# Six parts instead of four in a scatter, read-back and sum kernel, with a tail that is written out

### What does this kernel compute?

```python
h = tanh(edge_attr @ W1 + b1) @ W2 + b2          # 200000 x 64
msg = x[dst] * h
attn = exp(msg @ coef)                           # 200000 x 1
num = segment_sum(msg * attn, src, 12500)
den = segment_sum(attn, src, 12500)
out = layernorm(x + where(den > 0, num / den, num))
```

### What does the change do?

The steps are cut into six parts of 80, 104, 80, 56, 36 and 35 steps, whose regions hold 4, 5, 4, 3, 2 and 2 times 128 rows for each block. Read-back, picks and sums go by units of two blocks. A table (`UNITS`, `LOOPS`) places the units; the first unit of a part stands eight steps or a little more behind the end of that part, and the last 14 units of the fifth part stand behind the last step. The tail is straight-line code on all engines, in 28 groups of four or three blocks, finished in sets of 14, 7, 4 and 3 blocks; the scaling by the reciprocal deviation moves from ScalarE to VectorE, and the last two sets need no GpSimd. In a step VectorE makes the next step's one-hot of blocks (`make_hot`) right behind the slots. Of the lines taken out, the diff below shows the constants, ScalarE's scaling and the old place of `make_hot`; the others are in the kernel above.

```diff
-BODIES = (0, 13, 26, 39)
-PARTS = len(BODIES)
-CAP = (5, 5, 5, 4)
-FULL = (448, 448, 448, 320)
+STARTS = (0, 80, 184, 264, 320, 356)
+PARTS = len(STARTS)
+CAP = (4, 5, 4, 3, 2, 2)
+FULL = (304, 432, 304, 208, 112, 112)
+RINGS = (4, 6, 8, 8, 12)
+PICKS = (4, 3, 4, 5, 8)
+UNITS = {11: ((0, 4, 0, 16),), 22: ((0, 5, 0, 16),), 24: ((1, 6, 0, 16),), 32: ((1, 1, 0, 16),),
+         34: ((2, 9, 0, 16),), 39: ((2, 4, 0, 16),), 40: ((2, 4, 0, 10),),
+         41: ((3, 11, 0, 16),), 42: ((3, 11, 0, 16),), 43: ((3, 11, 0, 16),), 44: ((3, 11, 0, 16),),
+         45: ((3, 5, 0, 5), (4, 3, 11, 16)), 46: ((4, 11, 0, 16),), 47: ((4, 11, 0, 16),), 48: ((4, 10, 0, 14),)}
+AT_END = 14
+LOOPS = {2: (8, None, 0, ((1, 12),)), 12: (10, 0, 4, ((2, 9),)), 25: (7, 1, 6, ((3, 12),)), 35: (4, 2, 8, ((4, 20), (5, 20)))}
+LOOP_AT = (4, 6, 9, 0, 0)
...
+    SUBS = [(7 * g + a, n) for g in range(NF) for a, n in ((0, 4), (4, 3))]
+    FINISH = [(14 * f, 14, 4 * f + 3) for f in range(6)] + [(84, 7, 25), (91, 4, 26), (95, 3, 27)]
+    SHARED = 7
+    YR = 4
...
...
+            def still(i, steps=UNROLL):
+                places = [[] for _ in range(2 * UNROLL)]
+                for c, n, h0, h1 in UNITS.get(i, ()):
+                    for j in range(n):
+                        places[h0 + (2 * j + 1) * (h1 - h0) // (2 * n)].append((c, done[c] + j))
+                    done[c] += n
                 for u in range(steps):
+                    step(i * UNROLL + u, u, i, lambda: [put(still_unit(c, o)) for c, o in places[2 * u]])
+                    for c, o in places[2 * u + 1]:
+                        put(still_unit(c, o))
+                    if not places[2 * u] and not places[2 * u + 1] and waiting and waiting[0].c < PARTS - 1 and done[waiting[0].c] == NU:
+                        flush()
...
+            for o in range(NU - AT_END, NU):
+                put(still_unit(PARTS - 2, o))
+            while waiting:
+                flush()
...
+            def put(un):
+                if un.first:
                     for v in range(UNROLL):
+                        sp.wait_ge(scattered[v], 16 * J * len(range(v, STARTS[un.c + 1], UNROLL)))
+                if not isinstance(un.free, int) or un.free > 0:
+                    sp.wait_ge(sum_made, un.free)
+                C = CAP[un.c] * P
+                sp.dma_start(back0[un.c][:, un.v, :, :, :],
+                             rows_dram[bass.ds(un.b * C + PART[un.c], 2 * C), :].rearrange("(b p k) f -> p b k f", b=2, k=CAP[un.c])).then_inc(back0_in[un.v], 16)
...
+            for k, (b, n) in enumerate(SUBS):
+                if k >= TR:
+                    sp.wait_ge(sum_made, TAIL + k - TR + 1)
+                sp.dma_start(back1[:, k % TR, 0:n, :, :],
+                             rows_dram[PART[-1] + b * C:PART[-1] + (b + n) * C, :].rearrange("(b p k) f -> p b k f", b=n, k=CAP[-1])).then_inc(back1_in[k % TR], 16)
...
+                for f, (b, n, _) in enumerate(FINISH[:SHARED]):
+                    q = place(f)
+                    m = f + SHARED * again
+                    pool.wait_ge(den_ready, f + len(FINISH) * again + 1)
+                    if f >= YR or again:
+                        pool.wait_ge(out_done[q], 16 * outs_before(f, again))
+                    nc.gpsimd.tensor_tensor(y[q][:, 0:n, :], acc[:, b:b + n, 0:D], den[:, q, 0:n, :].to_broadcast([P, n, D]), ALU.mult).then_inc(y_scaled, 1)
                     pool.wait_ge(y_scaled, m + 1)
+                    nc.gpsimd.tensor_tensor(y[q][:, 0:n, :], y[q][:, 0:n, :], xres[:, b:b + n, :], ALU.add).then_inc(y_added, 1)
+                    pool.wait_ge(mean_ready, f + len(FINISH) * again + 1)
+                    nc.gpsimd.tensor_tensor(y[q][:, 0:n, :], y[q][:, 0:n, :], mean[:, q, 0:n, :].to_broadcast([P, n, D]), ALU.add).then_inc(y_centred, 1)
...
+            def sums(un):
+                pe.wait_ge(pick_ready, un.g + 1)
+                late(pe, sum_kept, un.g - 1)
+                for b in range(2):
+                    for k in range(CAP[un.c]):
+                        m = pe.matmul(psSums[un.half][:, b * ACC:(b + 1) * ACC], pick0[un.c][:, un.pick, b * CAP[un.c] + k, :],
+                                      back0[un.c][:, un.v, b, k, 0:ACC], start=(k == 0), stop=(k == CAP[un.c] - 1))
                 m.then_inc(sum_made, 1)
...
+            def tail():
+                for k in range(len(SUBS) + 1):
+                    if k < len(SUBS):
+                        b, n = SUBS[k]
+                        late(pe, turned_kept, k - len(psTail) + 1)
+                        pe.wait_ge(pick_ready, TAIL + k + 1)
+                        for j in range(n):
+                            for h in range(CAP[-1]):
+                                m = pe.matmul(psTail[k % len(psTail)][0:ACC, j * P:(j + 1) * P], back1[:, k % TR, j, h, 0:ACC],
+                                              pick1[:, k % TP, j * CAP[-1] + h, :], start=(h == 0), stop=(h == CAP[-1] - 1))
+                        m.then_inc(sum_made, 1)
+                    if k > 0:
+                        b, n = SUBS[k - 1]
+                        pe.wait_ge(turned_kept, k)
+                        late(pe, sums_ready, k - 2)
+                        for j in range(n):
+                            m = pe.transpose(psSums[(k - 1) % 2][:, j * ACC:(j + 1) * ACC], sumT[(k - 1) % 4][:, j * P:(j + 1) * P], ident[0:ACC, 0:ACC])
+                        m.then_inc(turned_back, 1)
...
-                act.wait_ge(rstd_ready, turn)
-                for k in range(FB):
-                    m = nc.scalar.mul(y[:, q, k, :], y[:, q, k, :], var[:, q, k, :])
-                m.then_inc(y_ready, 1)
...
+            def finish(f, again=0):
+                b, n, _ = FINISH[f]
+                q = place(f)
+                turn = f + len(FINISH) * again + 1
+                if f < SHARED:
+                    act.wait_ge(y_centred, f + SHARED * again + 1)
+                    for k in range(n):
+                        m = nc.scalar.activation(sq[:, k, :], y[q][:, k, :], ACT.Square, accum_out=var[:, q, k, :])
+                else:
+                    act.wait_ge(mean_ready, turn)
+                    for k in range(n):
+                        m = nc.scalar.activation(sq[:, k, :], y[q][:, k, :], ACT.Square, bias=mean[:, q, k, :], accum_out=var[:, q, k, :])
                 m.then_inc(y_squared, 1)
                 act.wait_ge(y_squared, turn)
-                act.wait_ge(rstd_ready, turn)
-                for k in range(FB):
-                    m = nc.scalar.mul(y[:, q, k, :], y[:, q, k, :], var[:, q, k, :])
-                m.then_inc(y_ready, 1)
+                nc.scalar.activation(var[:, q, 0:n, :], var[:, q, 0:n, :], ACT.Sqrt, scale=1.0 / D, bias=eps[:, 0:1]).then_inc(std_ready, 1)
...
+            def keep_turned(k):
+                b, n = SUBS[k]
+                act.wait_ge(sum_made, TAIL + k + 1)
+                late(act, turned_back, k - 3)
+                nc.scalar.copy(sumT[k % 4][:, 0:n * P], psTail[k % len(psTail)][0:ACC, 0:n * P]).then_inc(turned_kept, 1)
+            def finish_all(again):
+                k = 0
+                for f in range(len(FINISH)):
+                    while not again and k < min(len(SUBS), FINISH[f][2] + 7):
+                        keep_turned(k)
+                        k += 1
+                        if f > 0 and k == FINISH[f][2] + 5:
+                            send(f - 1, again)
+                    finish(f, again)
+                    if f > 0 and (again or FINISH[f][2] + 5 > len(SUBS)):
+                        send(f - 1, again)
+                send(len(FINISH) - 1, again)
...
                     nc.vector.tensor_reduce(slot[:, u, :], psRank[:, 0:J * NBK].rearrange("p (j b) -> p j b", j=J), AX.X, ALU.max).then_inc(slot_ready, 1)
+                    if real(s + 1) and not (isinstance(s, int) and s + 1 >= NG):
+                        make_hot(s + 1, u + 1)
                     if isinstance(s, int) and s == 1:
                         first_onehot(1)
                     if not isinstance(s, int) or s > 1:
...
-                if real(s + 1) and not (isinstance(s, int) and s + 1 >= NG):
-                    make_hot(s + 1, u + 1)
...
+            def keep(un):
+                if isinstance(un.g, int) and un.g == 0:
                     dve.wait_ge(acc_cleared, 1)
+                dve.wait_ge(sum_made, un.g + 1)
+                nc.vector.tensor_tensor(acc[:, bass.ds(un.b, 2), :], acc[:, bass.ds(un.b, 2), :],
+                                        psSums[un.half][:, 0:2 * ACC].rearrange("p (b f) -> p b f", b=2), ALU.add).then_inc(sum_kept, 1)
+            def put(un):
+                if len(waiting) > LAG:
+                    keep(waiting.pop(0))
+                waiting.append(un)
+                dve.wait_ge(back0_in[un.v], un.use * 16 + 16)
+                if isinstance(un.g, int) and un.g == 0:
                     dve.wait_ge(windows_checked, 1)
+                if not isinstance(un.unpicked, int) or un.unpicked > 0:
```

(196 more changed lines are left out.)

231 lines of the change are left out of this document (94 added, 137 removed).

### What does the profiler show before the change?

One profiled execution on the slowest core, in us unless ns is written; L12 is line 12 of the kernel. 1 busy time (PEld: TensorE's weight loads), 2 busy tenths in 40 slices (PEclk: granted clock), 3 DMA queues, 4 the chain that ended last, 5 costly groups with the idle time before them and its releaser, 6 DMA issues.

```text
span 2148.4 us, 55306 instructions
## 1 busy us (share of the span) xinstructions
PE 1804.5 (84%) x15578; PEld 1417.8 (66%) x15578; DVE 1394.5 (65%) x3611; ACT 984.9 (46%) x3874; POOL 1559.9 (73%) x1617
## 2 busy tenths in 40 slices
PE   6777787677799889889889888989987999999395
PEld 4555555455487777777667777777765778777395
DVE  5755555455577766766667667667755777777285
ACT  3654444444444444444444444444444444444066
POOL 3777777777777777777777777777777777777443
PEclk9998888988889989988899999999998999999698
DMA  6443333334544454454445444544444555553264
GB/s 180 120 108 97 97 91 92 102 92 130 143 130 137 121 130 129 126 128 122 115 128 128 132 128 121 131 129 126 122 113 114 139 130 139 131 136 99 64 161 100
DMA packets 288710, 261.31 MB, mean 122 GB/s; under 512 B 124380, under 2 KB 237743, under 8 KB 288635
## 3 DMA queue, kind: packets, MB, share of 16 engines
q1 hardware_dynamic: 221971, 199.20, 36.6%
q0 software_dynamic: 50048, 52.95, 7.6%
q10 hardware_dynamic: 16616, 8.27, 1.7%
HBM read 183.35 MB, written 76.88 MB: 121 GB/s over the span
## 4 chain that ended last, share of the span: by engine, by line
POOL 50%; PE 19%; issue 19%; DMA 6%; ACT 3%; DVE 2%; POOLq 1%; SPq 1%; DVEq 0%; ACTq 0%
POOL scattered_rows L553 49%; DMA scattered_rows<-rows,slot 5%; PE bank L741 4%; PE bank L717 3%; PE bank L654 3%; PE bank L664 2%; PE bank L671 1%; ACT rows L823 1%; PE bank L637 1%; PE bank L635 1%; PE bank L645 1%; PE bank L652 1%; PE bank L621 1%; DVE hot L1018 1%; DMA win<-in_x 1%
## 5 line engine op out<-in xcount | busy, mean ns | idle before, releaser
L553 POOL DMA_INDIRECT scattered_rows<-rows,slot x1564 | 1515.8, 969 | 503.5 <-issue 459.5
L1084 DVE TENSOR_REDUCE slot<-bank 128x4 uint32<-128x396 f32 x391 | 221.5, 566 | 501.2 <-DMA scattered_rows<-rows,slot 479.4
L840 ACT COPY edT<-bank 128x256 f32<-128x256 f32 x391 | 145.5, 372 | 606.1 <-PE bank L645 602.4
L717 PEld LDWEIGHTS bank<-back_all,index_f 128*128 128x128 f32 x2940 | 387.0, 200 | 47.5 <-issue 33.5
L823 ACT ACTIVATE rows<-rows 128x64 f32<-128x64 f32 x1564 | 411.9, 337 | 0.1
L717 PE MATMUL bank<-back_all,index_f 128*128 128x65 f32 x2940 | 378.4, 278 | 22.7 <-DVE acc L1131 22.7
L832 ACT COPY xg<-bank 128x256 f32<-128x256 f32 x391 | 145.7, 373 | 437.5 <-PE bank L664 424.0
L654 PE MATMUL bank<-W2d,h 128*128 128x128 f32 x1564 | 307.8, 324 | 0.0
L671 PE MATMUL bank<-edT,W1d 128*128 128x256 f32 x782 | 290.9, 456 | 2.8 <-ACT edT L840 2.8
L618 PE MATMUL bank<-hot,drop_own 128*128 128x396 bf16 x391 | 139.5, 357 | 159.1 <-DVE slot L1084 158.6
L1041 DVE TENSOR_TENSOR rows<-bank,xg 128x256 f32<-128x256 f32 x391 | 164.3, 420 | 151.3 <-ACT xg L832 147.8
(11 more groups left out here) (121 smaller groups left out, 2765.2 us busy)
## 6 DMA issues: line engine op xcount, KB each, us to landing
ed<-in_edge_attr SPq DMA_DIRECT2D x390, 128.0 KB
rel_all<-relative_dst SPq DMA_DIRECT2D x194, 256.0 KB
back_all<-scattered_rows SPq DMA_DIRECT2D x294, 165.0 KB
scattered_rows<-rows,slot POOLq DMA_INDIRECT x1564
scattered_rows<-zero SPq DMA_DIRECT2D x33, 396.0 KB, 4.5
index_i<-scattered_rows SPq DMA_DIRECT2D x98, 132.0 KB, 2.2
win<-in_x SPq DMA_DIRECT2D x391, 32.0 KB
scattered_rows<-zero ACTq DMA_DIRECT2D x7, 693.0 KB
```

Source lines behind the costliest of these rows:

```text
L553: nc.gpsimd.indirect_dma_start(out=rows_dram[:, :], out_offset=bass.IndirectOffsetOnAxis(ap=slot[:, v, j:j + 1], axis=0), in_=rows[:, v, j ...
L717: m = pe.matmul(psSums[u % 2][:, 0:ACC], pick0[:, u % PR, k, :], back0[:, u, k, 0:ACC], start=(k == 0), stop=(k == CAP[c] - 1))
L1084: nc.vector.tensor_reduce(slot[:, u, :], psRank[:, 0:J * NBK].rearrange("p (j b) -> p j b", j=J), AX.X, ALU.max).then_inc(slot_ready, 1)
```

### How long did it take before?

| | before |
|---|---|
| time, median of 3 | 2156.26 us (2155.07 to 2158.0) |
| profiled execution, its own time | 2150.51 us |
| its span | 2148.4 us |
| mean granted TensorE clock | 0.909 |
| POOL (GpSimd) busy | 1559.9 us, 73% of the span |
| PE (TensorE matmul) busy | 1804.5 us, 84% |
| DVE (VectorE) busy | 1394.5 us, 65% |
| ACT (ScalarE) busy | 984.9 us, 46% |
| the 1564 indirect scatters (L553, POOL) | 1515.8 us busy, 969 ns each, 503.5 us idle before them, 459.5 us of it "issue" |
| last scatter starts | 2021.0 us |

### What did the forecast say?

The prediction took GpSimd's scatters to bound the steps and VectorE to become the longest in the tail, where TensorE had set the time. Its sum was 2156 - 42 (tail) - 3 (start) = 2111 us, range 2096 to 2129.

### Did it help?

The edit saved 1.6% of the run time.

| | before | changed |
|---|---|---|
| median | 2156.94 us (2155.07 to 2158.0) | 2122.67 us (2120.65 to 2125.52) |
| ratio, with its 95% interval | | 0.9843 [0.9826, 0.986] |
| span of the profiled execution | 2148.4 us | 2118.6 us |
| last scatter starts | 2021.0 us | 2023.9 us |
| from there to the end | 127.4 us | 94.7 us |

The kernel is 34.3 us faster; the forecast was 45.

The account below looks back on a forecast made before the run.

Parts of the forecast that it names:

- GpSimd bounds the steps, the last scatter stays near 2021 us: Steps: GpSimd issues scatters at 1.27 us each, all 1564 are kept, so the steps still end near 2021 us.
- The feared way, starving scatters in the last 130 steps: Last 130 steps: TensorE or SyncE holds up slots, scatters starve 0.4 us or more a step, 2170 us; slower: chance 0.04.
- TensorE has room for 66 matmuls in eight steps: Steps: later read-backs take up to 66 matmuls instead of 60, about 1.5 us more of 40.6 us, and still fit.
- The earlier one-hot brings 3 us at the start: Start of the steps: making the one-hot earlier may shorten it by a few microseconds, counted as 3 us.
- The 14 units behind the last step fit into TensorE's idle time: Behind the last step: they need about 15 us of the about 30 us TensorE waits for the last scatters.
- The sums halve to 47 us, picks to 31: Tail: the halved last region cuts TensorE's sums from 94.3 to about 47 us, VectorE's picks from 62.4 to about 31.
- VectorE has 67 us in the tail: Tail: picks, the scaling taken from ScalarE, additions and means come to an estimated 67 us, making VectorE the longest.
- ScalarE's 62 us: Tail: ScalarE keeps the squares (23.7 us), their accumulator reads and the copies, about 62 us.
- The tail takes 81 us: Tail: VectorE's work, filling the pipe and the last set's chain take about 81 us instead of 123, 42 us less.
- 14 us allowed: Tail: allowance for filling the pipe and the last set's chain, beside VectorE's 67 us in the 81 us.
- 42 + 3: Whole kernel: 42 us less from the tail and 3 us from the earlier one-hot at the start.

### Why was the prediction right in direction and 11 us too high in gain?

The main cause of the 34 us is the smaller region of the last part: two times 128 rows for each block instead of four, which cut TensorE's sums in the tail from 94.3 to 51.6 us. With this region put back to four, and the rings of reads and picks cut so that it fits, the kernel took 2176.3 us instead of 2119.1, and the stretch from the last scatter to the end took 131.1 us instead of 93.3, against 127.4 in the kernel before. These 37.8 us are more than the whole gain of the tail, so the tail's new form brings nothing while the region holds four. Whether the small region needs the new form, or would gain as much in the old one, no run tells.

- **GpSimd bounds the steps, the last scatter stays near 2021 us: right, within some microseconds.** It started at 2023.9, 2022.7, 2027.7, 2024.4 and 2021.9 us in the five traces that share the changed steps, so always later than the 2021.0 us of the kernel before, and 1564 scatters of 0.97 us with 0.3 us between them fill nearly all of it. In two of the five a scatter took 971 ns instead of 967, which makes 6 us; the cause is open.
- **The feared way, starving scatters in the last 130 steps: it did not come.** From 1560 us on GpSimd waited 2.7 to 5.8 us for rows in these traces, 9.8 us in the kernel before. With the last region put back to four, and more zeroing with it, it was 22.3 us.
- **TensorE has room for 66 matmuls in eight steps: right.** It was busy for 404 of 430 us, 94%, and the scatters kept their 1.27 us.
- **The earlier one-hot brings 3 us at the start: not borne out.** Alone in the kernel before it left the time as it was within the noise, ratio 0.9994 [0.9984, 1.0004], and the last scatter started at 2020.0 instead of 2021.0 us. By 110 us six traces with the changed start showed 62 to 65 scatters, the kernel before 63. The step that failed was to count a shorter chain in the first steps as time, where the gaps of GpSimd mostly changed their name: 10.3 us less waiting for rows, 10.2 us more "issue".
- **The 14 units behind the last step fit into TensorE's idle time: right.** They ended by 2006 us, and the last scatter came at 2023.9 us.
- **The sums halve to 47 us, picks to 31: right.** They measured 51.6 and 29.8 us. The 4.6 us on the sums are nearly all the clock. TensorE had been idle since 2006 us, the granted clock was 0.50 from 2024 to 2035 us, its lower level of 1.2 GHz, and the first 28 entries took 5.95 us, where later groups of 28 take about 3.1 (1.75 and 1.31 us for 16 and 12). TensorE was idle again for 2 of the 3 us from 2053 us on, the clock was 0.50 from 2058 to 2060 us, and 16 entries took 3.21 us.
- **VectorE has 67 us in the tail: met, partly by chance.** It was busy for 67.3 us from 2024 us on, but about 3 us of that are instructions held up by GpSimd in the last sets (a 4-column addition took 1.68 us instead of 0.17), which the estimate didn't have. ScalarE's 62 us were too high: it was busy for 42.6 us, since the estimate added squares and accumulator reads, and these overlap (a square of 0.24 us and a read of 0.19 us come every 0.24 us). That left VectorE the longest all the more.
- **The tail takes 81 us: wrong, and the main miss.** From the landing of the first read (2029.1 us) to the end it took 89.5 us. The term that was too small is what VectorE's work doesn't fill: 14 us allowed, 22 us measured. Of these, 12.7 us are waits for turned sums. 4.9 us of them lie in the first 18 us, where TensorE still sets the pace, and 7.8 us where ScalarE's copy of the next sums stands behind the squares of a set: 2.57, 1.31, 0.92, 0.93 and 2.10 us. In a set of the repeating part VectorE works 8.6 us and waits 0.93, since a loop through GpSimd's subtraction, ScalarE's squares, the copy behind them, TensorE's turning back and VectorE's addition, scaling and means takes 9.52 us. Another 5.8 us lie between VectorE's last instruction and the end, and 1.8 us are waits for the roots of the last sets. The first read, for its part, landed 5.2 us behind the start of the last scatter, 4.4 in the kernel before.

The sum was 42 + 3; measured were 32.7 and -2.9 us in the first pair of traces and 34.3 us between medians.

That the waits of the repeating part come from the order of work was tested. With one copy moved ahead of the squares, 14 blocks took 10.12 us instead of 9.52 and the kernel 4.7 us more. With the scaling left out they took 8.53 us, the same wait of 0.93 us stayed, and the kernel took 3.1 us less. With the means moved ahead of the addition the wait vanished, but VectorE's scaling ran into GpSimd's subtraction (2.20 us instead of 1.09), 14 blocks took 10.07 us, and the time was unchanged: 0.9852 of the kernel before, against 0.985. So the loop is shown, and so is that cutting it in this place pays nothing. It explains about 1 us in each set and not the 22 us as a whole. What of these a better order could give back is open; it wasn't tried further.

The Trainium skill, "Perfetto Trace Analysis", section "Optimization Strategy", advises to find the gaps of the engine that one optimizes for and what it waits for there. By that rule VectorE's gaps led to the copy behind the squares. The trace agrees on the releaser, and the run with the copy moved shows that closing one gap opens another, of 1.53 us.

### What carries over to other kernels?

What stands behind the last transfer that everything waits for costs its full length, so make the last part small: with its table halved, in a tail written anew, 33 us came off 127, and with the table put back they were gone. When an engine stops being the bound, don't take the next one's busy time plus a pipe filling as the new length; follow one tile through all engines in their program order and see whether that path closes into a loop (here 9.52 us against 8.6 us of work). A wait that an order removes is worth only what the next dependency or collision leaves.

### What did the runs show of the hardware that was not expected?

VectorE and GpSimd hold each other up until an instruction is done. In the kernel with the means moved ahead, VectorE's multiplication of two SBUF operands began at 2073.94 us, during GpSimd's subtraction (2073.51 to 2075.20 us), and ended 0.94 us behind it, at 2076.14; it took 2.20 us instead of 1.09. It goes the other way too: in the same kernel GpSimd's multiplication of 448 columns started at 2095.57 us, before such a multiplication of VectorE ended (2094.36 to 2096.56 us), and took 1.78 us instead of 0.94. In the changed kernel an addition of four columns did the same in the last sets:

```profile
2098.68 1.69 POOL L625 TENSOR_TENSOR back_all<-back_all,mean 128x896 f32<-128x896 f32 x1 [3.38 <-DVE mean L1261]
2098.70 1.68 DVE L1238 TENSOR_TENSOR fix<-acc,fix 128x4 f32<-128x4 f32 x1
```

The picks, which read one operand from PSUM, ran beside GpSimd at their usual 1.22 us: one started at 2082.90 us, inside GpSimd's instruction of 2081.92 to 2083.61 us. The Trainium skill, "SBUF — State Buffer", section "Who interferes with whom", says that a VectorE instruction with two SBUF inputs contends with a GpSimd instruction that reads SBUF, and that their shared port pair is an exclusive lock, for which the order of issue decides who blocks. The trace agrees, with these 2.20, 1.78 and 1.68 us.
